# T of the first step alternating with quarters of H of the second, in a kernel for a recommender tower

## The chip, the cores and the metric

The kernel runs on all eight cores of one Trainium2 chip. Each core takes 64 of the 512 samples and holds all weights; nothing is exchanged. The metric is the device time in microseconds (us) of the slowest core.

## The reference

For each sample, 32 ids pick 32 rows of 64 numbers from 32 tables; these rows are the sample's fields x (32 fields, 64 numbers k each). Three layers of a compressed interaction network follow, and then a small dense tower:

```python
# layer i, for each sample b: all pairs of a row j of h and a field z, weighted by W_i, kept per k
nxt = einsum('bjk,bzk,ojz->bok', h, inp, W_i) + b_i
h, o = nxt[:, :64], nxt[:, 64:]      # last layer: o = nxt (128 rows)
z = concat(o of all three layers).sum over k
h = relu(concat([z, dense]) @ W_top1 + b_top1)
h = relu(h @ W_top2 + b_top2)
y = h @ W_top3
```

All is float32.

## The kernel before, in words

A core works its 64 samples off in four steps (STEPS) of 16 samples. A tile t holds two samples on the 128 partitions (64 numbers k each), so a step has 8 tiles (TILES). For one step n:

- GpSimd gathers the rows of the tables (`lookups`, line 293), four indirect DMAs a step: two halves v of the fields, each in two parts h. TensorE transposes each half (`x_transposes`, line 329; `later_fields(n)` does both halves of a later step), ScalarE copies x out of PSUM (`x_copy`, line 605; line 666 for step 0).
- VectorE multiplies pairs of fields (`pairs`, line 735) into `products`. The pairs must then stand on the partitions. In step 0 TensorE transposes them in ten units (`unit_transposes`, line 341) and ScalarE copies each (line 612). In steps 1 to 3 VectorE turns them in 32 x 32 blocks (line 761, four parts a step, semaphore `pt_ready`).
- H, the first layer's rows kept for the next, is a sum over pairs. In step 0 `h_matmuls(chunk)` (line 349) adds five chunks, two units each. In steps 1 to 3 `h_later(n)` (line 373) adds 40 columns of 32 pairs in four parts, one for each turned part, on tiles of 32 rows, in PSUM banks 4 to 7.
- H is transposed back: `h_transposes` (line 358) and `ht_copy` (line 623) in step 0, `h_turned` (line 386) and `ht_later_copy` (line 637) after it, semaphores `h_evac`, `h_tr` and `ht_ready`.
- T = the products of a tile times H: `t_matmuls` (lines 409 and 411), four matmuls a tile on quarters of the array of 64 x 64, each tile in two PSUM banks. ScalarE copies each tile (`t_copy`, line 233, semaphore `t_copied`).
- The second layer's G2 from T and W1: `g2_whole` (line 439), `g2_opening` (line 419) and `g2_mirrored` (lines 455 and 472). For step n it runs within step n+1, between the parts of T of that step.

At the end line 541 folds sums that VectorE made of the turned pairs (`first_sums`, line 778, `later_sums`, line 785), and the third layer and the dense tower follow.

All is ordered by hand: each engine runs its own list, and waits on counting semaphores. For the order around the change:

- TensorE in step 0: units 0 to 3, chunk 0, units 4 and 5, x of step 1, chunk 1, units 6 and 7, chunk 2, units 8 and 9, chunks 3 and 4, half of H's transpositions, two tiles of T, the other half, six tiles of T. Then `h_later(1)`, which waits for six copied tiles (line 366), as tiles 0, 1, 3, 4 and 5 of T lie in banks 4 to 7; then x of step 2, and `g2_whole(0)`.
- TensorE in step 1: after the last tile of T, x of step 3 (lines 529 to 531), and the end of `g2_mirrored(0)`. Then `h_later(2)`.
- GpSimd: gathers of steps 0 and 1, copies of x of step 0 into `products` (lines 304 and 305), gathers of step 2, copies of step 1, gathers of step 3, copies of steps 2 and 3. The gathers of step 3 wait for marks (line 314): the fourth of VectorE's first sums, and the first three turns of step 2 (`pt_ready` 5 to 7).
- ScalarE: in the order of TensorE's results; VectorE: products of step 0, products and turns of step 1, first sums, products and turns of step 2, later sums of step 1, and so on.
- SP (SyncE) issues the loads of weights; W1d comes in eight pieces, each with a mark (lines 259 to 261).

Of the kernel before, what the change touches and what calls it, by code (L numbers as in the profile page):

```python
# [25 lines left out]
TILES = 8  # L26
# [24 lines left out]
NU = CHUNKS * QUADS  # L51
# [3 lines left out]

T_FIRST_BANKS = (4, 6, 0, 4, 2, 6, 0, 2)
T_FIRST_REUSED = (None, None, None, 0, None, 1, 2, 4)
T_FIRST_ORDER = (0, 1, 4, 5, 2, 3, 6, 7)
# [4 lines left out]
PARTS = 4  # L63
# [31 lines left out]
def dlrm_tower(nc, ids_and_starts, table, eye, w0_pairs, w0_swapped, b1_rows, smalls, w1d, w1h, w0z_pairs, w0z_swapped,  # L95
# [3 lines left out]
    with ctx:  # L99
# [19 lines left out]
        H_sb = sb("H_sb", [P, TILES, P])  # L119
        H_T_flat = sb("H_T", [P, TILES * C])  # L120
        H_T = H_T_flat[:, :].rearrange("p (i q o) -> p i q o", q=QUADS, o=C)
# [114 lines left out]
        def _(sp):  # L236
# [22 lines left out]
            for i, mark in enumerate(((unit_evac, 6), (unit_evac, 7), (unit_evac, 8), (unit_evac, 9),  # L259
                                      (pt_ready, 1), (h_evac, 1), (pt_ready, 3), (pt_ready, 4))):  # L260
                piece(mark, W1d[:, :, :].rearrange("p z o -> p (z o)"), w1d, w1d_in, 8, i)
# [23 lines left out]
        def _(pool):  # L285
# [27 lines left out]
            field_copies(1)  # L313
            lookups(3, marks=((sums_ready, 4), (pt_ready, 5), (pt_ready, 6), (pt_ready, 7)))
            for n in range(2, STEPS):
# [8 lines left out]
        def _(pe):  # L324
# [29 lines left out]

            def h_transposes(half):
                pe.wait_ge(h_evac, half + 1)
                for i in range(2):
                    last = nc.tensor.transpose(HT_BANKS[half][:, i].rearrange("p q o -> p (q o)"),
                                               H_sb[:, 2 * half + i, :], ident[:, :])
                last.then_inc(h_tr, 1)  # L360

            def h_later(n):


                pe.wait_ge(w0r_in, 16 * Q * Q)
                pe.wait_ge(t_copied, TILES * n if n >= 2 else 6)
                for part in range(PARTS):
                    pe.wait_ge(pt_ready, PARTS * (n - 1) + part + 1)
                    for j in range(PART_COLUMNS * part, PART_COLUMNS * (part + 1)):
                        out = slice(C * (j % 2), C * (j % 2) + C)  # L370
                        for q in range(Q):
                            r = slice(32 * q, 32 * q + 32)
                            last = mm(H_LATER[out, q], W0R[r, j % Q, j // Q, :],  # L373
                                      pt_later(n)[r, j].rearrange("p t r -> p (t r)"),
                                      start=(j < 2), stop=(j >= COLUMNS - 2), tile_position=(32 * q, out.start))
                last.then_inc(h_ready, 1)

# [11 lines left out]
            def t_matmuls(n, first=0, last_t=TILES):  # L389
                if first == 0:  # L390
                    pe.wait_ge(x_copied, n + 1)
                for i in range(first, last_t):
                    if i == 0:
                        pe.wait_ge(ht_ready, 2 * n + 1)
                    elif i == (4 if n == 0 else 2):
                        pe.wait_ge(ht_ready, 2 * n + 2)
                    if n == 0:
                        if i == 2:
                            pe.wait_ge(x_evac, 3)
                        if T_FIRST_REUSED[i] is not None:  # L400
                            pe.wait_ge(t_copied, T_FIRST_REUSED[i] + 1)
                    elif i >= 3:
                        pe.wait_ge(t_copied, TILES * n + i - 2)
                    t = t_of(n, i)
# [89 lines left out]
            def units(first, last):  # L494
                for u in range(first, last):
                    unit_transposes(u)
# [3 lines left out]
            h_matmuls(0)  # L500
            units(4, 6)
            pe.wait_ge(x_evac, 1)
            later_fields(1)
            h_matmuls(1)
            units(6, 8)
            h_matmuls(2)
            units(8, NU)
            h_matmuls(3)
            h_matmuls(4)
            h_transposes(0)  # L510
            t_matmuls(0, 0, 2)
            h_transposes(1)
            t_matmuls(0, 2)

            for n in range(1, STEPS):
                h_later(n)
                if n == 1:
                    pe.wait_ge(t_copied, TILES)
                    later_fields(2)
                g2_whole(n - 1, 0, 4)  # L520
                g2_opening(n - 1)
# [79 lines left out]
        def _(act):  # L601
# [18 lines left out]

            def ht_copy(half):
                act.wait_ge(h_tr, half + 1)
                copy(H_T[:, 2 * half:2 * half + 2], HT_BANKS[half]).then_inc(ht_ready, 1)  # L623

# [25 lines left out]

            def t_copies(n, first=0, last=TILES):
                for i in range(first, last):
                    act.wait_ge(t_ready, TILES * n + i + 1)
                    t_copy(copy, n, i).then_inc(t_copied, 1)
# [9 lines left out]
            for v in range(2):  # L664
                act.wait_ge(x_tr, v + 1)
                copy(X_fields[:, 0:TILES, HF * v:HF * v + HF],
                     X_FIRST[v].rearrange("p (t f) -> p t f", f=HF)).then_inc(x_evac, 1)
            unit_copies(0, 6)
            act.wait_ge(x_tr, 3)
            x_copy(1, X_BANKS[1])  # L670
            unit_copies(6, NU)
            act.wait_ge(small_in, 16)
            h_copy()
            ht_copy(0)
            t_copies(0, 0, 1)
            ht_copy(1)
            t_copies(0, 1)
            act.wait_ge(zb_ready, 1)
# [224 lines left out]
```

## Time and profile before

| | us |
|---|---|
| three timed executions | 115.48, 123.31, 124.62 (median 123.31) |
| the profiled execution | 116.08 |
| its span on the slowest core (5) | 114.3 |
| spans of the eight cores | 111.8, 112.6, 113.8, 113.0, 113.3, 114.3, 113.2, 110.7 |
| TensorE busy (core 5) | 103.1 (90%) |
| VectorE busy | 69.9 (61%) |
| ScalarE busy | 45.2 (40%) |
| GpSimd busy | 22.5 (20%) |

The span runs from the first to the last instruction of a core; the device time has a little around it. Busy shares are means over the whole span; what a change is worth is read from its stage. PE is TensorE's matmuls, PEld its loads of weights, DVE VectorE, ACT ScalarE, POOL GpSimd, SP SyncE. In a row, "x4" is a count, and the bracket at its end is the idle time of the engine ahead of it with what ended it. PEclk is the share of TensorE's clock that was granted.

### The profile page before, as it was taken

What the parts mean: (1) busy time and instruction counts of PE and PEld (TensorE: products, weight loads), DVE (VectorE), ACT (ScalarE), POOL (GpSimd) and SP (SyncE); (2) the same over time, 40 slices, a digit from 0 to 9 for tenths busy, and PEclk for the clock granted to TensorE, in tenths of its full rate; (3) what the DMA queues carried; (4) which work ended last, traced back from release to release, by engine and by line L of the source; (5) the groups of instructions that cost most, each with busy time, mean ns of one, the idle gap of its engine ahead of it and who ended that gap; (6) DMA issues with size and microseconds to landing.
All of it is one profiled execution on the core that took longest, in us unless ns stands there. A gap on an engine that the chain in (4) does not pass through costs nothing.

```text
span 114.3 us, 3730 instructions; the slowest of 8 cores (110.7 to 114.3 us)
## 1 busy us (share of the span) xinstructions
PE 103.1 (90%) x1690; PEld 71.4 (62%) x1690; DVE 69.9 (61%) x109; ACT 45.2 (40%) x84; POOL 22.5 (20%) x31
## 2 busy tenths in 40 slices
PE   5965979789999999739999999999999999999981
PEld 2324526244777967325667967695796657988870
DVE  1078959999996999999999999990000000000111
ACT  4004354559614247715014167703217784110130
POOL 0788983600021033503100000020000002000000
PEclk9999999999999999975599999999999999999999
DMA  1611323483323022333101141633000000000000
GB/s 26 129 34 35 81 72 81 97 161 96 93 58 74 0 57 61 58 97 101 40 20 37 40 96 56 197 89 75 1 0 6 0 6 0 6 0 6 0 0 0
DMA packets 6419, 5.96 MB, mean 52 GB/s; under 512 B 1523, under 2 KB 5876, under 8 KB 6404
## 3 DMA queue, kind: packets, MB, share of 16 engines
q1 hardware_dynamic: 5892, 5.21, 17.0%
q0 software_dynamic: 512, 0.53, 3.5%
q8 instruction: 13, 0.21, 0.9%
q14 instruction: 2, 0.02, 0.1%
HBM read 5.07 MB, written 0.00 MB: 44 GB/s over the span
## 4 chain that ended last, share of the span: by engine, by line
PE 66%; DMA 8%; DVE 7%; POOL 7%; ACT 5%; issue 5%; ACTq 0%; DVEq 0%; POOLq 0%
PE psum L373 14%; PE psum L439 12%; PE psum L409 10%; PE psum L472 9%; POOL E L293 7%; DMA E<-table,row_ids 6%; DVE products L735 4%; PE psum L349 3%; PE psum L386 3%; DVE PT L761 2%; ACT T_sb L233 2%; PE psum L341 2%; PE psum L576 2%; PE psum L555 2%; DMA lookup<-ids_and_starts 1%
## 5 line engine op out<-in xcount | busy, mean ns | idle before, releaser
L735 DVE TENSOR_TENSOR products<-X 128x512 f32<-128x512 f32 (+1 forms) x64 | 27.7, 500 | 3.7 <-ACT X L605 2.4
L233 ACT COPY T_sb<-psum 128x704 f32<-128x704 f32 x32 | 22.5, 790 | 14.3 <-PE psum L411 14.3
L293 POOL DMA_INDIRECT E<-table,row_ids x16 | 16.7, 1044 | 28.2 <-DVE sums L778 10.7
L409 PE MATMUL psum<-products,H_T 64*64 64x336 f32 x128 | 20.5, 447 | 0.8 <-ACT H_T L623 0.6
L411 PE MATMUL psum<-products,H_T 64*64 64x336 f32 x128 | 20.5, 447 | 0.0
L439 PE MATMUL psum<-T_sb,W1d 128*64 128x256 f32 (+3 forms) x256 | 19.3, 303 | 0.0
L793 DVE TENSOR_TENSOR G_sb<-psum,G_part 128x128 f32<-128x128 f32 x2 | 0.5, 286 | 28.5 <-ACT G_part L648 28.5
L761 DVE STREAM_TRANSPOSE PT<-products 128x1280 f32<-128x1280 f32 x12 | 17.7, 1496 | 0.0
L439 PEld LDWEIGHTS psum<-T_sb,W1d 128*64 128x64 f32 x256 | 14.7, 137 | 3.6 <-issue 0.9
L785 DVE TENSOR_REDUCE sums_later<-PT 128x40 f32<-128x1280 f32 x12 | 16.8, 1473 | 0.0
L373 PE MATMUL psum<-PT,W0R 32*64 32x256 f32 x480 | 16.2, 414 | 0.1
L373 PEld LDWEIGHTS psum<-PT,W0R 32*64 32x64 f32 x480 | 12.0, 146 | 4.3 <-issue 3.1
L472 PE MATMUL psum<-T_sb,W1d 64*64 64x128 f32 (+2 forms) x384 | 13.7, 284 | 0.0
L409 PEld LDWEIGHTS psum<-products,H_T 64*64 64x64 f32 x128 | 8.8, 133 | 7.1 <-ACT T_sb L233 0.8
L472 PEld LDWEIGHTS psum<-T_sb,W1d 64*64 64x64 f32 x384 | 11.0, 140 | 2.4 <-issue 0.2
L320 POOL TENSOR_TENSOR G_sb<-G_sb,G_part 128x256 f32<-128x256 f32 x3 | 2.4, 810 | 41.7 <-ACT G_part L648 41.7
L630 ACT ACTIVATE H_sb<-psum,half_b 128x512 f32<-128x512 f32 x6 | 3.8, 684 | 13.9 <-PE psum L373 13.9
L411 PEld LDWEIGHTS psum<-products,H_T 64*64 64x64 f32 x128 | 8.7, 133 | 0.0
L612 ACT COPY PT<-psum 128x512 f32<-128x512 f32 x10 | 5.4, 589 | 4.6 <-PE psum L341 4.6
L329 PE MATMUL psum<-ident,E 128*128 128x128 f32 x8 | 2.5, 329 | 4.9 <-DMA E<-table,row_ids 4.9
L341 PEld LDWEIGHTS psum<-ident,products 128*128 128x128 f32 x40 | 4.4, 142 | 3.6 <-DVE products L735 2.6
L481 PE MATMUL psum<-zeros 128*128 128x512 bf16 x13 | 5.1, 579 | 1.2 <-DVE zeros L717 1.2
(72 smaller groups left out, 81.8 us busy)
## 6 DMA issues: line engine op xcount, KB each, us to landing
W1d<-w1d SPq DMA_DIRECT2D x8, 128.0 KB, 3.3
W2c<-w2c SPq DMA_DIRECT2D x8, 128.0 KB, 2.3
W0R<-W0T SPq DMA_DIRECT2D x16, 40.0 KB
W1h<-w1h SPq DMA_DIRECT2D x4, 128.0 KB, 2.7
Wt<-wt SPq DMA_DIRECT2D x4, 128.0 KB
E<-table,row_ids POOLq DMA_INDIRECT x16, 3.0
Wt_z<-wt_z SPq DMA_DIRECT2D x1, 256.0 KB
W0T<-w_pairs SPq DMA_DIRECT2D x1, 160.0 KB, 3.1
```

The costliest lines, as they stand in the source:

```text
L233: return copy(T_slots[:, :, first:first + 2], t_bank(n, i).rearrange("p h c -> p c h"))
L293: nc.gpsimd.indirect_dma_start(out=E[:, n, v, K * h:K * h + K], out_offset=None, in_=table, in_offset=bass.IndirectOffsetOnAxis(ap=row_ids ...
L341: last = nc.tensor.transpose(bank[:, P * i:P * i + P], pairs, ident[:, :])
L373: last = mm(H_LATER[out, q], W0R[r, j % Q, j // Q, :], pt_later(n)[r, j].rearrange("p t r -> p (t r)"), start=(j < 2), stop=(j >= COLUMNS ...
L409: mm(out[0:C, HF:SLOTS], weights, products[r, n % 2, t, CROSSES:PRODUCTS], start=True, stop=True, tile_position=(C * h, 0))
L411: last = mm(out[C:P, 0:HF + PAIRS], weights, products[r, n % 2, t, 0:HF + PAIRS], start=True, stop=True, tile_position=(C * h, C))
L439: last = mm(whole[C * v:C * v + C, smp * 4 * a:], W1d[:, HF * v + k, :], T[:, row + 4 * a:row + HF, :], start=(k == 0), stop=(k == HF - 1) ...
L472: last = mm(out[C * served:C * served + C, 0:smp * 4 * a], W1d[half, HF * served + k, :], moving, start=False, stop=(k == HF - 1), tile_po ...
L612: copy(part, bank).then_inc(unit_evac, 1)
L735: return tt(out, x[:, :, z0:z0 + nz].unsqueeze(3).broadcast_to(shape), x[:, :, y0:y0 + ny].unsqueeze(2).broadcast_to(shape), ALU.mult)
L761: nc.vector.transpose(pt_later(n)[:, PART_COLUMNS * part:PART_COLUMNS * (part + 1)].rearrange("p j t r -> p t j r"), products[:, n % 2, :, ...
L785: nc.vector.reduce_sum(sums_later[:, columns, TILES * (n - 1):TILES * n], pt_later(n)[:, columns], axis=mybir.AxisListType.X).then_inc(sum ...
```

## The change

T of step 0 is put into banks 0 to 3 alone: even tiles in banks 0 and 1, odd ones in banks 2 and 3. Each tile from the third on waits until the tile two before it is copied. Both halves of H's transpositions come ahead of T, and ScalarE's copies of them too. TensorE then runs two tiles of T and one part (ten columns, 40 of line 373's 160 matmuls) of H of step 1, four times; the wait of `h_later(1)` for copied tiles is gone.

x of step 1 is transposed after units 6 and 7, not after units 4 and 5, and ScalarE copies it after unit 7. x of step 2 is transposed after the first 16 matmuls of `g2_whole(0)`, not ahead of them. The gathers of step 3 get other marks: the first, third and fifth of VectorE's first sums, and the second H_T copy of step 1 (`ht_ready` 4). Three of the last four pieces of W1d get other marks.

```diff
-T_FIRST_BANKS = (4, 6, 0, 4, 2, 6, 0, 2)
-T_FIRST_REUSED = (None, None, None, 0, None, 1, 2, 4)
+T_FIRST_BANKS = (0, 2, 0, 2, 0, 2, 0, 2)
...
             for i, mark in enumerate(((unit_evac, 6), (unit_evac, 7), (unit_evac, 8), (unit_evac, 9),
-                                      (pt_ready, 1), (h_evac, 1), (pt_ready, 3), (pt_ready, 4))):
+                                      (unit_evac, 10), (h_evac, 1), (t_copied, 1), (pt_ready, 2))):
                 piece(mark, W1d[:, :, :].rearrange("p z o -> p (z o)"), w1d, w1d_in, 8, i)
...
-            lookups(3, marks=((sums_ready, 4), (pt_ready, 5), (pt_ready, 6), (pt_ready, 7)))
+            lookups(3, marks=((sums_ready, 1), (sums_ready, 3), (sums_ready, 5), (ht_ready, 4)))
...
-            def h_transposes(half):
-                pe.wait_ge(h_evac, half + 1)
-                for i in range(2):
-                    last = nc.tensor.transpose(HT_BANKS[half][:, i].rearrange("p q o -> p (q o)"),
-                                               H_sb[:, 2 * half + i, :], ident[:, :])
-                last.then_inc(h_tr, 1)
+            def h_transposes():
+                for half in range(2):
+                    pe.wait_ge(h_evac, half + 1)
+                    for i in range(2):
+                        last = nc.tensor.transpose(HT_BANKS[half][:, i].rearrange("p q o -> p (q o)"),
+                                                   H_sb[:, 2 * half + i, :], ident[:, :])
+                    last.then_inc(h_tr, 1)
 
-            def h_later(n):
+            def h_later(n, first=0, last_part=PARTS):
                 pe.wait_ge(w0r_in, 16 * Q * Q)
-                pe.wait_ge(t_copied, TILES * n if n >= 2 else 6)
-                for part in range(PARTS):
+                if n >= 2:
+                    pe.wait_ge(t_copied, TILES * n)
+                for part in range(first, last_part):
                     pe.wait_ge(pt_ready, PARTS * (n - 1) + part + 1)
...
-                last.then_inc(h_ready, 1)
+                if last_part == PARTS:
+                    last.then_inc(h_ready, 1)
...
-                    elif i == (4 if n == 0 else 2):
+                    elif i == (2 if n else 1):
                         pe.wait_ge(ht_ready, 2 * n + 2)
-                    if n == 0:
-                        if i == 2:
-                            pe.wait_ge(x_evac, 3)
-                        if T_FIRST_REUSED[i] is not None:
-                            pe.wait_ge(t_copied, T_FIRST_REUSED[i] + 1)
-                    elif i >= 3:
-                        pe.wait_ge(t_copied, TILES * n + i - 2)
+                    if n == 0 and i == 0:
+                        pe.wait_ge(x_evac, 3)
+                    banks = 3 if n else 2
+                    if i >= banks:
+                        pe.wait_ge(t_copied, TILES * n + i - banks + 1)
...
             units(4, 6)
+            h_matmuls(1)
+            units(6, 8)
             pe.wait_ge(x_evac, 1)
             later_fields(1)
-            h_matmuls(1)
-            units(6, 8)
             h_matmuls(2)
             units(8, NU)
             h_matmuls(3)
             h_matmuls(4)
-            h_transposes(0)
-            t_matmuls(0, 0, 2)
-            h_transposes(1)
-            t_matmuls(0, 2)
+            h_transposes()
+            for part in range(PARTS):
+                t_matmuls(0, 2 * part, 2 * part + 2)
+                h_later(1, part, part + 1)
 
             for n in range(1, STEPS):
-                h_later(n)
+                if n > 1:
+                    h_later(n)
+                g2_whole(n - 1, 0, 4)
                 if n == 1:
-                    pe.wait_ge(t_copied, TILES)
                     later_fields(2)
-                g2_whole(n - 1, 0, 4)
                 g2_opening(n - 1)
...
-            unit_copies(0, 6)
+            unit_copies(0, 8)
             act.wait_ge(x_tr, 3)
             x_copy(1, X_BANKS[1])
-            unit_copies(6, NU)
+            unit_copies(8, NU)
             act.wait_ge(small_in, 16)
             h_copy()
-            ht_copy(0)
-            t_copies(0, 0, 1)
-            ht_copy(1)
-            t_copies(0, 1)
+            ht_copy()
+            t_copies(0)
```

ScalarE's `ht_copy` and `t_copies` lose their arguments accordingly: `ht_copy` copies both halves, `t_copies(n)` all eight tiles.

## Rows read from the trace of the kernel before

**Rows 1.** Spans and mean granted clock of the cores.

```profile
core 3: 113.0 us, clock 1.000
...
core 5: 114.3 us, clock 0.970
```

**Rows 2.** TensorE in order of time, core 5: start us, us, engine, line, shape, [idle before].

```profile
50.42 0.47 PE L329 MATMUL psum<-ident,E 128*128 128x128 f32 x1 [2.60 <-DMA E<-table,row_ids]
```

**Rows 3.** The chain that ended last, core 5: start us, us, what.

```profile
50.89 2.13 PE psum L472 x24
53.02 6.35 PE psum L373 x160
...
72.77 0.98 PE psum L472 x24
```

**Rows 4.** Windows, core 5: busy us (count) by engine, PEclk, DMA share, GB/s.

```profile
47.50:53.00 5.50, 2.90 (x37) 1.65 (x34) 5.50 (x5) 2.50 (x5) 1.02 (x4) 0.72 0.38 104
...
59.30:73.80 14.50, 14.45 (x258) 10.78 (x250) 14.50 (x17) 7.64 (x12) 0.00 (x0) 1.00 0.30 86
```

**Rows 5.** TensorE in order of time, core 5, end of step 0's transpositions.

```profile
15.68 0.33 PE L329 MATMUL psum<-ident,E 128*128 128x128 f32 x1 [0.84 <-DMA E<-table,row_ids]
...
16.95 1.09 PE L341 MATMUL psum<-ident,products 128*128 128x128 f32 x8
...
20.00 1.94 PE L349 MATMUL psum<-PT,W0T 128*64 128x512 f32 x8
```

**Rows 6.** TensorE in order of time, core 5, T and H, 23 to 43 us.

```profile
23.57 0.46 PE L409 MATMUL psum<-products,H_T 64*64 64x336 f32 x1 [0.55 <-ACT H_T L623]
...
28.49 0.49 PE L409 MATMUL psum<-products,H_T 64*64 64x336 f32 x1 [0.20 <-ACT T_sb L233]
...
29.22 4.57 PE L373 MATMUL psum<-PT,W0R 32*64 32x256 f32 x160
...
34.09 1.95 PE L439 MATMUL psum<-T_sb,W1d 128*64 128x256 f32 x16
...
40.70 0.49 PE L409 MATMUL psum<-products,H_T 64*64 64x336 f32 x1
...
42.45 0.61 PE L455 MATMUL psum<-X,b_sb 64*64 64x128 f32 x8
```

**Rows 7.** VectorE in order of time, core 5.

```profile
16.45 3.31 DVE L735 TENSOR_TENSOR products<-X 128x512 f32<-128x512 f32 x8 [1.31 <-ACT X L605]
...
25.96 2.90 DVE L761 STREAM_TRANSPOSE PT<-products 128x1280 f32<-128x1280 f32 x2
...
35.52 3.31 DVE L735 TENSOR_TENSOR products<-X 128x512 f32<-128x512 f32 x8 [1.06 <-ACT X L605]
...
44.74 2.90 DVE L761 STREAM_TRANSPOSE PT<-products 128x1280 f32<-128x1280 f32 x2
```

**Rows 8.** ScalarE in order of time, core 5.

```profile
25.61 4.86 ACT L233 COPY T_sb<-psum 128x704 f32<-128x704 f32 x7
...
38.02 0.37 ACT L637 COPY H_T<-psum 128x256 f32<-128x256 f32 x1 [0.52 <-PE psum L386]
```

**Rows 9.** GpSimd, core 5: the last gather of step 3; landings of all gathers.

```profile
46.52 0.94 POOL L293 DMA_INDIRECT E<-table,row_ids  x1 [1.88 <-DVE PT L761]
...
DMA to landing us min/median/max: 2.4/3.0/3.9
```

**Rows 10.** TensorE and VectorE in order of time, core 3.

```profile
15.95 1.08 PE L349 MATMUL psum<-PT,W0T 128*64 128x512 f32 x4 [0.79 <-ACT PT L612]
...
50.88 0.33 PE L329 MATMUL psum<-ident,E 128*128 128x128 f32 x1 [2.47 <-DMA E<-table,row_ids]
...
52.27 4.57 PE L373 MATMUL psum<-PT,W0R 32*64 32x256 f32 x160
...
76.54 1.11 PE L373 MATMUL psum<-PT,W0R 32*64 32x256 f32 x29 [1.21 <-issue]
...
17.18 3.31 DVE L735 TENSOR_TENSOR products<-X 128x512 f32<-128x512 f32 x8 [1.85 <-ACT X L605]
```

More of the change, by code:

```diff
@@ L619, in h_copy, with ht_copy @@
                                          bias=small[:, B0:B0 + 1]).then_inc(h_evac, 1)
-            def ht_copy(half):
-                act.wait_ge(h_tr, half + 1)
-                copy(H_T[:, 2 * half:2 * half + 2], HT_BANKS[half]).then_inc(ht_ready, 1)
+            def ht_copy():
+                for half in range(2):
+                    act.wait_ge(h_tr, half + 1)
+                    copy(H_T[:, 2 * half:2 * half + 2], HT_BANKS[half]).then_inc(ht_ready, 1)
             def h_later_copy(n):
@@ L649, in g2_copy, with t_copies @@
                          g2_banks(n)[1][:, cols * part:cols * (part + 1)]).then_inc(g2_copied, 1)
-            def t_copies(n, first=0, last=TILES):
-                for i in range(first, last):
+            def t_copies(n):
+                for i in range(TILES):
                     act.wait_ge(t_ready, TILES * n + i + 1)
```

## Prediction

> **What bounds the kernel now.** I read the spans and clocks of the cores first. The slowest, core 5, takes 114.3 us at a mean granted clock of 0.970, while core 3 takes 113.0 us at 1.000, so a little of the time is clock and most is not [rows 1]. The profiled execution took 116.08 us, 1.78 us around that span. The three timed executions took 115.48, 123.31 and 124.62 us; the profiled one is 7.23 us below their median. The sum is made against 116.08, and the 1.78 us are taken as unchanged.
>
> Next, TensorE in order of time. It works with hardly a gap from 23 us on, except in one place: after the first transposition of x of step 3, which begins at 50.42 - 2.60 - 0.33 = 47.49 us, it sits 2.60 us until the gathered rows of the second half land [rows 2]. The chain of waits shows what follows: 24 matmuls of line 472 in 2.13 us, which take 0.98 us at the same place one step later, and 160 of line 373 in 6.35 us against 4.57 us [rows 3, 6]. The windows give the reason: the granted clock is 0.72 in that stretch, a mean over both levels, 2.4 and 1.2 GHz, and back at 1.00 from 59.3 us on [rows 4]. The engine had been idle before it fell. Idling alone doesn't decide it: core 3 sat 2.47 us at that place and kept 1.00 [rows 1, 10]. So the place costs 2.6 us of idling on core 5 and (2.13 - 0.98) + (6.35 - 4.57) = 2.93 us of clock. From 59.3 to 73.8 TensorE is busy 14.45 of 14.50 us [rows 4]: there only fewer matmuls would help. VectorE is just as full up to there, but TensorE doesn't wait for it.
>
> **Step 1's fields (x of step 1) two units later.** Today TensorE transposes them after units 4 and 5, and waits 0.84 us for gathered rows [rows 5]. The wait began at 14.84, after the first of the two transpositions, so units 4 and 5 were done by some 14.6 us. Put behind chunk 1 of H (0.97 us, half of the 1.94 us row) and units 6 and 7 (1.09 us), the transpositions come at 14.6 + 2.1 = 16.7 us, after that landing: the wait goes, and H is complete some 0.85 us earlier, at 21.1 instead of 21.94 us [rows 5]. The price is VectorE's. ScalarE now copies units 6 and 7 ahead of x, until 17.3 us, and x until 17.7 us, so step 1's products start at 17.75 instead of 16.45 us, 1.3 us later, and each of their four turns with them: the third ends at 27.41 + 1.3 = 28.7, the fourth at 28.86 + 1.3 = 30.2 us [rows 7]. GpSimd's copies of the same x move too; nobody needs them before the T of step 1 at 40 us.
>
> **T of step 0 and quarters of H of step 1 in turn.** No matmul is added. With T in banks 0 to 3 alone, line 373's sums in banks 4 to 7 need no longer wait for six copies of T. H's transpositions now stand together ahead of the first T, with the second half's wait on ScalarE. From H complete to the first T it took 23.57 - 21.94 = 1.63 us [rows 5, 6]; that the second transpositions stand there too, while ScalarE copies, I cost at nothing, as their 0.44 us fit beside the copies, so the first T comes at 22.7 us. A tile of T takes 1.75 / 3 = 0.58 us [rows 6], a quarter of line 373 4.57 / 4 = 1.14 us. A change of tile shape is seen once: the last tile and the change take 29.22 - 28.49 = 0.73 us, so the change costs about 0.15 us, and at least nothing; I take 0.1 us, as weights load ahead. Seven changes stand where one stood. Pair by pair: T until 23.8, quarter until 25.05; 26.25, 27.5; 28.7, 30.0 (it needs the third turn of 28.7: nothing to spare); 31.2, 32.45 us (fourth turn 30.2: 1.1 us to spare). ScalarE's copy takes 4.86 / 7 = 0.69 us [rows 8], two in 1.4 us against 2.4 us for a pair of tiles with its quarter, so the two pairs of banks don't stall TensorE. Line 373 ended at 29.22 + 4.57 = 33.79; gain 1.35 us with the 0.85 us above. Were every change free it would be 1.9 us; at 0.44 us each, the length of a whole matmul, about -0.7 us, a loss.
>
> The Trainium skill (TensorEngine Tiling (Array Packing), Key Properties) says that a change of tiling mode drains TensorE. Read as a wait for the whole matmul in flight, six more changes would cost 2.6 us and the forecast would be 113.5 us. The 0.73 us row speaks for the smaller price.
>
> **Fields of step 2 behind 16 matmuls of line 439.** The same work in another order. They would be copied at 32.45 + 1.95 + 0.4 + 0.4 = 35.2 us [rows 6]. VectorE had waited 1.06 us for them and started at 35.52 us; now its first sums, moved by 1.3 us, hide them: they end at 34.46 + 1.3 = 35.8 us, so it starts 0.3 us later [rows 7]. The second half of H's turning waits for that copy too; it stands behind line 419 and the first half, which cover its 0.4 us. Without that cover the edit would cost those 0.4 us.
>
> **Gathers of step 3.** This is the edit that pays. Their last mark is now the end of the second H_T copy, at 38.39 us before [rows 8], about 37 us after the shift, instead of a turn of step 2 that let it go at 46.52 us [rows 9]. GpSimd takes 1 us, the longest landing is 3.9 us [rows 9], so the rows are there at 42 us. TensorE wants them at 47.49 - 1.35 = 46.1 us: 4 us to spare. Copies of fields stand behind the gathers on GpSimd and gain from it. The stretch from 47.49 to 53.02 us, 5.5 us, shrinks to two transpositions and 0.98 us, 1.45 us: 4.05 us less. With no idling before it I expect 1.00 granted, so line 373 takes 4.57 us: 1.78 us less. What is late next? The fourth turn of step 2, ready at 47.64 + 0.3 us [rows 7]; its quarter is wanted at 47.5 + 3.4 = 50.9 us. It isn't.
>
> **W1d's loads** have earlier marks. The last is the second turn of step 1, over when the third begins, at 25.96 + 1.3 = 27.3 us at the latest; with 1 us allowed for its issue and the gathers' longest landing, 3.9 us, it is there at 32.2 us. The matmuls that need it come at 32.5 instead of 34.09 us [rows 6, 7, 9]: nothing.
>
> **The sum.** Core 5: 114.3 - 1.35 - 4.05 - 1.78 = 107.1 us. On core 3 less can be gained [rows 10]. Its clock never fell. ScalarE copied its units late, so TensorE waited for that copy, not for rows, and began chunk 1 at 15.95 us. Two units, two transpositions and the copies put step 1's products at 15.95 + 0.97 + 1.09 + 0.4 + 0.6 = 19.0 instead of 17.18 us. H is no earlier, and the alternation ends only some 0.55 us sooner. The stretch from 50.88 - 2.47 - 0.33 = 48.08 to 52.27 us loses 4.2 - 1.4 = 2.8 us. That gives 113.0 - 0.55 - 2.8 = 109.7 us, which includes a pause of 1.21 us within line 373 of step 3 that its row puts down to issue. Five other cores have it as well, shorter or as long; on core 5 it would make 108.3 us. The time is the slowest core's: 109.7 + 1.78 = **111.5 us**.
>
> The Trainium skill (Runtime: NRT & Kernel Launch, Instruction fetch mechanics) says that a sequencer streams its instructions in blocks through a DMA queue of its own, at a cost mostly hidden. By that the pause would be near 0, and the time 110.3 us. The 1.21 us row stands against it.
>
> **Rivals.**
> 1. *VectorE becomes the bound.* The third turn has nothing to spare on core 5. If x of step 1 comes 1.5 us later than I think, TensorE idles 1.5 us inside the alternation, and the clock may fall there as it did: 1.5 + 2.93 = 4.4 us, 115.9 us. Against it: pairs of turns take 2.90 us in both steps [rows 7].
> 2. *The change doesn't do what it says*: the rows of step 3 still come after TensorE wants them, by 2.6 us. Only the 1.35 us remain: 114.7 us. Against it are the 4 us to spare.
> 3. *Slower: the granted clock falls without idling*, because eight cores now work without the pause. On core 5, 5.55 us of work took 8.48 us in the disturbed stretch, 0.53 us more for each us of work. The place would be the steps after 47 us; from 4.6 / 0.53 = 8.7 us of such work on, the gain is gone, and one step's worth, 14.5 us, costs 7.7 us: 119.2 us. For it: the two longer timed executions, which this trace doesn't explain. Against it: 1.00 granted over 14.45 busy us [rows 4].
>
> **How the numbers follow.** About 2% can be told from no change here. Forecast 0.72, rival 1 0.12, rival 2 0.06, rival 3 0.10. The forecast's own range is 107.8 us (core 5 without pause, changes free, 106.5 + 1.78, and 0.5 us for my estimates ahead of the first T) to 113.5 us (a whole matmul lost at each change). Its tails and the rivals carry the range upward. Since two of three timed executions lie 7.2 and 8.5 us above the profiled one, and a measurement may hold such ones, it ends at 111.5 + 7.8 = 119.3 us, where rival 3 lies too. Faster by over 2% is most of the forecast and a part of the first two rivals, 0.76; within 2% the rest of those, 0.15; slower 0.09.
>
> **What would show it.** Right: no wait for rows in front of the second transposition of step 3, granted 1.00 from 23 to 66 us on all cores, 160 matmuls of line 373 of step 2 in 4.6 us starting near 47.5 us on core 5, four groups of 40 of them in step 1, the last ending near 32.5 us. Wrong: gaps in front of the third or fourth group with VectorE's turn as releaser, tiles of T spaced wider than 0.6 us, or 0.72 granted somewhere without a wait before it.

## The result, and the profile after

The changed kernel takes 112.2 us, the median of ten executions (111.59 to 114.43); the kernel before, on the same chip, 119.75 us (114.89 to 124.62). Executions in which the cores of a die ran at a lower granted clock are left out of the ratio, which is 0.9705, 95% interval 0.9663 to 0.9747: 3.0% faster. The forecast was 111.5 us. Against the profiled execution of before, 116.08 us, it said 3.9% less; against the median of the three times shown, 123.31 us, 9.6% less, and that comparison didn't hold: five of the ten executions of before now lie at 114.9 to 116.3 us.

The profiled execution took 112.39 us, 1.8 us around its span. Spans and clocks of the cores, answering to [rows 1]:

```profile
core 0: 110.6 us, clock 1.000
...
core 3: 109.5 us, clock 0.996
core 4: 109.3 us, clock 1.000
core 5: 109.3 us, clock 1.000
```

Core 5 lost 5.0 us and core 3 3.5 us; core 0, which the forecast had not followed, is now the last. The windows of core 5 over the alternation, the stretch of [rows 4] and the later one:

```profile
22.70:34.50 11.80, 11.77 (x226) 5.96 (x228) 11.80 (x16) 6.19 (x9) 1.41 (x2) 1.00 0.50 98
47.50:53.00 5.50, 5.50 (x166) 4.06 (x164) 5.50 (x5) 3.47 (x7) 1.26 (x3) 1.00 0.25 74
...
59.30:73.80 14.50, 14.44 (x370) 11.26 (x366) 14.50 (x17) 6.34 (x10) 0.73 (x1) 1.00 0.25 70
```

TensorE is busy 5.50 of 5.50 us where it was busy 2.90, and the granted clock, the value ahead of the DMA share, is 1.00 where it was 0.72. TensorE in order of time on core 5, answering to [rows 2, 3, 5 and 6] (line 375 is line 373 of before, 328 is 329, 440 is 439, 473 is 472):

```profile
16.86 0.38 PE L328 MATMUL psum<-ident,E 128*128 128x128 f32 x2
...
21.78 0.80 PE L359 MATMUL psum<-ident,H_sb 128*128 128x128 f32 x4 [0.64 <-ACT H_sb L618]
...
26.76 1.52 PE L375 MATMUL psum<-PT,W0R 32*64 32x256 f32 x40
28.22 0.49 PE L410 MATMUL psum<-products,H_T 64*64 64x336 f32 x1
...
32.91 1.52 PE L375 MATMUL psum<-PT,W0R 32*64 32x256 f32 x40
34.37 1.95 PE L440 MATMUL psum<-T_sb,W1d 128*64 128x256 f32 x16
36.25 0.44 PE L328 MATMUL psum<-ident,E 128*128 128x128 f32 x2
...
48.03 0.44 PE L328 MATMUL psum<-ident,E 128*128 128x128 f32 x2
48.40 1.21 PE L473 MATMUL psum<-T_sb,W1d 64*64 64x192 f32 x24
49.53 5.19 PE L375 MATMUL psum<-PT,W0R 32*64 32x256 f32 x160
```

No transposition of x waits (no bracket at 16.86, 36.25 and 48.03). But the alternation ends at 34.4 us, later than the 33.79 us of before and far from the forecast 32.45: a quarter holds TensorE for 28.22 - 26.76 = 1.46 us, not 1.14. VectorE and GpSimd on core 5, answering to [rows 7 and 9]:

```profile
18.00 3.61 DVE L735 TENSOR_TENSOR products<-X 128x512 f32<-128x512 f32 x8 [2.62 <-ACT X L606]
...
27.54 2.90 DVE L761 STREAM_TRANSPOSE PT<-products 128x1280 f32<-128x1280 f32 x2
...
37.13 3.57 DVE L735 TENSOR_TENSOR products<-X 128x512 f32<-128x512 f32 x8 [1.09 <-ACT X L606]
```

```profile
39.21 1.04 POOL L292 DMA_INDIRECT E<-table,row_ids  x1 [1.95 <-ACT H_T L639]
```

The chain of core 0 has two pauses in it. Quarters begin at 28.02 and 31.57, 3.55 us apart, where 25.27 and 28.02 are 2.75 apart; and 160 matmuls of step 2 fall into 157 and 3:

```profile
25.27 1.45 PE psum L375 x40
...
28.02 1.45 PE psum L375 x40
...
31.57 1.45 PE psum L375 x40
...
50.94 4.49 PE psum L375 x157
55.43 0.64 PE psum L375 x3
```

### The profile page after: what moved, and what is told of

It is laid out like the page before. It is cut to its first block, busy times and chain, and to the rows that moved or that the text cites. A ratio compares the mean times of both kernels' runs of the same rounds, so it can differ in the third digit from the quotient of the medians.

```text
span 110.6 us, 3732 instructions; the slowest of 8 cores (108.4 to 110.6 us)
## 1 busy us (share of the span) xinstructions
PE 102.7 (93%) x1690; PEld 70.4 (64%) x1690; DVE 69.3 (63%) x109; ACT 45.4 (41%) x84; POOL 21.9 (20%) x31
## 4 chain that ended last, share of the span: by engine, by line
PE 86%; DMA 4%; issue 3%; POOL 3%; ACT 2%; DVE 1%; DVEq 0%; ACTq 0%
PE psum L440 17%; PE psum L410 17%; PE psum L375 14%; PE psum L473 10%; PE psum L340 5%; PE psum L389 5%; PE psum L348 4%; POOL E L292 3%; DMA E<-table,row_ids 2%; PE psum L577 2%; PE psum L456 2%; PE psum L556 2%; DMA lookup<-ids_and_starts 2%; ACT PT L613 2%; PE psum L412 1%
## 5 line engine op out<-in xcount | busy, mean ns | idle before, releaser
L735 DVE TENSOR_TENSOR products<-X 128x512 f32<-128x512 f32 (+1 forms) x64 | 27.1, 494 | 7.0 <-issue 4.1
L412 PE MATMUL psum<-products,H_T 64*64 64x336 f32 x128 | 21.4, 448 | 0.1
L410 PE MATMUL psum<-products,H_T 64*64 64x336 f32 x128 | 20.7, 448 | 0.1
L375 PEld LDWEIGHTS psum<-PT,W0R 32*64 32x64 f32 x480 | 11.5, 131 | 4.7 <-issue 3.2
L473 PE MATMUL psum<-T_sb,W1d 64*64 64x128 f32 (+2 forms) x384 | 12.7, 272 | 0.0
L473 PEld LDWEIGHTS psum<-T_sb,W1d 64*64 64x64 f32 x384 | 10.5, 135 | 2.1 <-issue 0.2
L482 PE MATMUL psum<-zeros 128*128 128x512 bf16 x13 | 5.6, 619 | 1.2 <-DVE zeros L717 1.2
L348 PE MATMUL psum<-PT,W0T 128*64 128x512 f32 x20 | 5.4, 618 | 1.0 <-ACT PT L613 1.0
```

The source lines that it names most:

```text
L348: last = mm(H_BANK[C * quad:C * quad + C], W0T[:, chunk, :], PT[:, chunk, 4 * quad:4 * quad + 4, :].rearrange("p t k -> p (t k)"), start=f ...
L375: last = mm(H_LATER[out, q], W0R[r, j % Q, j // Q, :], pt_later(n)[r, j].rearrange("p t r -> p (t r)"), start=(j < 2), stop=(j >= COLUMNS ...
L410: mm(out[0:C, HF:SLOTS], weights, products[r, n % 2, t, CROSSES:PRODUCTS], start=True, stop=True, tile_position=(C * h, 0))
L412: last = mm(out[C:P, 0:HF + PAIRS], weights, products[r, n % 2, t, 0:HF + PAIRS], start=True, stop=True, tile_position=(C * h, C))
L473: last = mm(out[C * served:C * served + C, 0:smp * 4 * a], W1d[half, HF * served + k, :], moving, start=False, stop=(k == HF - 1), tile_po ...
L735: return tt(out, x[:, :, z0:z0 + nz].unsqueeze(3).broadcast_to(shape), x[:, :, y0:y0 + ny].unsqueeze(2).broadcast_to(shape), ALU.mult)
```

## The experiments

Theory A: the gathers' marks earn all of the gain, and the alternation costs. Theory B: the alternation gains too, as forecast. "The stage" below is the time from H complete to the end of the first 160 matmuls of H of a later step: 11.85 us before on all eight cores, and 12.63 us in the changed kernel on cores without a pause in it.

**The marks alone** in the kernel before.

```
-            lookups(3, marks=((sums_ready, 4), (pt_ready, 5), (pt_ready, 6), (pt_ready, 7)))
+            lookups(3, marks=((sums_ready, 1), (sums_ready, 3), (sums_ready, 5), (ht_ready, 4)))
```

> The kernel before with the new marks of the gathers of step 3 and nothing else of the change. Theory A (the marks earn everything, the alternation costs about 1 us): no wait for rows in front of x of step 3, granted clock 1.00 throughout, line 373 of step 1 still ends near 33.8 us on a core like 5, and the time is 111.2 to 112.2 us, no slower than the changed kernel (112.2). Theory B (the alternation and the moved x of step 1 earn a part of it): 113 to 114.5 us, 1 us or more above the changed kernel.

114.23 us (112.18 to 120.32, seven executions), the kernel before 117.81 us on that chip, too scattered for an interval. The median lies where Theory B put it and the lowest execution where Theory A did, so the time decides nothing. In the profiled execution core 7 completed H at 24.45 us, some 2 us after the others, and on cores 4 to 7 the stage has pauses (13.0 to 13.6 us). The stages say more: cores 0 to 3 keep 11.85 us, and on all eight 15.20 us pass from its end to H of step 2, against 17.4 to 19.2 us before. TensorE on core 0 there:

```profile
47.24 0.44 PE L329 MATMUL psum<-ident,E 128*128 128x128 f32 x2
47.61 1.21 PE L472 MATMUL psum<-T_sb,W1d 64*64 64x192 f32 x24
48.74 4.59 PE L373 MATMUL psum<-PT,W0R 32*64 32x256 f32 x160
```

Both transpositions stand together. In core 0's chain of waits the 24 matmuls take 1.14 us and the 160 take 4.5, against 2.13 and 6.35 us in [rows 3], and from 46 to 62 us the granted clock is 1.00 on all eight cores: one edit removes the wait and the clock's fall behind it.

**The old marks** in the changed kernel, the same two lines exchanged.

> The changed kernel with the old marks of the gathers of step 3. Theory A: TensorE waits 2 to 4 us again for rows in front of x of step 3 and the granted clock falls behind that wait on some cores: 116 to 118 us. Theory C (the wait is hidden, since TensorE comes to that place 1 us later than before and the clock falls only by chance): under 113.5 us.

119.47 us (118.38 to 121.59), ratio 1.0187 (1.0119 to 1.0256): slower than before by 1.2 to 2.6%, and above the expected 116 to 118 us. The chain and the windows of core 1:

```profile
47.33 4.54 DMA E<-table,row_ids
...
52.38 2.13 PE psum L473 x24
54.51 5.54 PE psum L375 x160
```

```profile
47.00:62.00 15.00, 10.65 (x211) 6.68 (x205) 15.00 (x21) 4.68 (x9) 2.74 (x6) 0.77 0.33 66
62.00:75.00 13.00, 12.94 (x254) 10.14 (x261) 13.00 (x13) 6.92 (x12) 0.00 (x0) 1.00 0.31 81
```

The wait is back and longer, as VectorE's turns, which the old marks wait for, come later in the changed kernel; 24 matmuls take 2.13 us again. The wait is 2.5 to 4.4 us long on the eight cores. With the old marks, the rest of the change is a loss.

**No alternation**: the changed kernel with T and H in the old order, with the old banks and waits. The core of the edit:

```
-            h_transposes()
-            for part in range(PARTS):
-                t_matmuls(0, 2 * part, 2 * part + 2)
-                h_later(1, part, part + 1)
+            h_transposes(0)
+            t_matmuls(0, 0, 2)
+            h_transposes(1)
+            t_matmuls(0, 2)
+            h_later(1)
```

> The changed kernel with T of step 0 and H of step 1 in the old order, banks and waits; x of step 1 and 2, the gathers and the loads as changed. Theory A (a change of tile shape costs about 0.22 us, and there are six more): from H of step 0 complete to line 375's end of step 1 the stretch falls from 12.6 to 13.4 us back to about 11.9 us, and the time from 112.2 to 111.0 us. Theory B (the alternation hides ScalarE's copies and earns): the stretch grows by 0.5 us or more and the time is 112.7 us or above.

114.12 us, ratio 0.9676 (0.9601 to 0.9751), which doesn't tell it from the changed kernel. The time lies where Theory B put it, but the stage is 11.82 to 11.85 us on cores 0 to 3, as Theory A said. So it ran again beside the changed kernel on one chip:

> The changed kernel itself, as a control on the chip of the next three. Both theories: about 0.97 of the kernel before. H complete to the end of line 375's first 160 matmuls 12.6 us without a pause and up to 13.4 us with one, 1.45 us for a quarter of them, 15.1 us from there to the next 160.

> The changed kernel without its alternation, beside the changed kernel on one chip. Theory A (the marks of the gathers earn all, the alternation costs): H complete to the end of the first 160 matmuls of H of a later step 11.84 us, so 0.8 us below the changed kernel on every core, and 0.8 to 1.6 us less in all, a ratio to the kernel before of 0.956 to 0.963 where the changed kernel has 0.97. Theory B (the alternation gains what the earlier start of step 1's H gives it): 0.5 us longer than the changed kernel in all, 0.975.

111.85 us (111.59 to 114.47) against 112.61 us (111.73 to 116.7) for the changed kernel, whose stage is 12.64 us on all eight cores. The stage without alternation is 11.82 us on cores 0 to 3, but 12.63 to 12.68 on cores 4 to 7, where line 373 has a pause in it; those cores end last, so the 0.76 us between the medians can't come from this stage: on them it is as long in both kernels. In the profiled executions core 4 gained 0.6 us by an earlier H and 0.8 us by a shorter pause in H of step 2. On no core does the alternation shorten its stage by more than 0.04 us, so Theory B falls; that it costs 0.8 us is shown on cores 0 to 3 only, and not that it costs the kernel time. What the alternation does is seen on core 0, first without it, then in the changed kernel:

```profile
23.00 0.46 PE L410 MATMUL psum<-products,H_T 64*64 64x336 f32 x1 [0.55 <-ACT H_T L625]
...
27.88 0.49 PE L410 MATMUL psum<-products,H_T 64*64 64x336 f32 x1 [0.17 <-ACT T_sb L233]
...
28.61 4.58 PE L373 MATMUL psum<-PT,W0R 32*64 32x256 f32 x160
```

```profile
22.56 0.46 PE L410 MATMUL psum<-products,H_T 64*64 64x336 f32 x1
...
23.86 1.52 PE L375 MATMUL psum<-PT,W0R 32*64 32x256 f32 x40
25.31 0.49 PE L410 MATMUL psum<-products,H_T 64*64 64x336 f32 x1
...
26.60 1.52 PE L375 MATMUL psum<-PT,W0R 32*64 32x256 f32 x40
```

Eight tiles of T in a row take 28.61 - 23.00 = 5.61 us, paced by ScalarE's copies of 0.69 us [rows 8]; in pairs 4 x (23.86 - 22.56) = 5.2 us. That gains 0.4 us. The quarters take 4 x 1.45 = 5.80 us in place of 4.58: that loses 1.2 us.

**Halves and single tiles.** Is it the change of tile shape that costs? Four tiles of T and two quarters in turn make three changes; one tile of T and pieces of 4 columns (32 matmuls) or 1 column (8 matmuls) in turn make fifteen.

```
-            for part in range(PARTS):
-                t_matmuls(0, 2 * part, 2 * part + 2)
-                h_later(1, part, part + 1)
+            for part in range(0, PARTS, 2):
+                t_matmuls(0, 2 * part, 2 * part + 4)
+                h_later(1, part, part + 2)
```

```
+                    columns = range(PART_COLUMNS * part, PART_COLUMNS * (part + 1))
+                    if of_two is not None:
+                        columns = columns[4:] if of_two else columns[:4]
...
+            for i in range(TILES):
+                t_matmuls(0, i, i + 1)
+                h_later(1, i // 2, i // 2 + 1, i % 2)
```

> Four tiles of T and two quarters of H in turn, three changes of tile shape in place of seven. If each change costs about 0.2 us (12.63 us with seven, 14.02 us with fifteen): 12.63 - 4 x 0.2 = 11.8 us from H complete to the end of the first 160 matmuls, and as four tiles of T in two pairs of banks wait for ScalarE's copies of 0.69 us each, some 0.2 us more, 12.0 us. If a quarter is slow for its banks (sums in banks 4 to 7 beside T in 0 to 3) and not for the changes: 12.6 us as before, with 1.45 us for each 40 matmuls.

> The changed kernel with one tile of T and an eighth of line 375 (16 or 24 matmuls) in turn, so 15 changes of tile shape in place of 7, with the same matmuls. Theory A (each change costs 0.2 to 0.25 us): the stretch from the first T to line 375's end of step 1 grows by 8 x 0.22 = 1.8 us and the time to about 114 us. Rival (the stretch is long because of ScalarE's copies, the turns or pauses put down to issue, not because of the changes): within 0.4 us of the changed kernel's 112.2 us.

The stage is 12.51 to 12.53 us with three changes on cores 0 to 3, 12.64 with seven, and 14.02 us with fifteen, which at first looks like a price for each change, though with three changes 12.0 us were expected. In all 112.65 us, and 114.84 to 123.71 us (four executions, the lower two 114.84 and 115.05). The pieces themselves (line 375, and 378 in the second kernel), in the chains of core 0, three changes first:

```profile
26.14 2.34 PE psum L375 x80
...
29.27 0.78 ACT T_sb L232
```

```profile
23.59 1.05 PE psum L378 x32
...
25.37 0.59 PE psum L378 x8
```

Line 373's loop has 20 columns of 32 pairs, five in a quarter, and each column is eight matmuls of the trace; the 40 and ten given in the descriptions of the kernel and of the change are wrong. Ten columns take 2.34 us, next to nothing above half of 4.57; there TensorE pays in waits for ScalarE's copies. Nor are the banks to blame, as these are the same. One column takes 0.59 us, 2.6 times its share of 4.57 / 20 = 0.23. A price for a change explains neither. Line 373 sends even columns to one half of the output partitions and odd ones to the other. If two columns lie side by side, a pair takes 2 x 0.23 = 0.46 us, and so does one alone. The last of a quarter's five columns has nothing beside it: 3 x 0.46 = 1.37 us. In the old order the next quarter's first column stood there. The starts of the single matmuls fit: on core 0 of the changed kernel a quarter's 40 start in six rounds 0.22 to 0.27 us apart, four rounds of eight, then, for the last column, two of four. An edit tested it next.

**Even pieces**: 4, 6, 4 and 6 columns, with as many changes and the same turns waited for.

```
-                    for j in range(PART_COLUMNS * part, PART_COLUMNS * (part + 1)):
+                    columns = range(PART_COLUMNS * part - part % 2 * odd,
+                                    PART_COLUMNS * (part + 1) - (1 - part % 2) * odd)
+                    for j in columns:
...
-                h_later(1, part, part + 1)
+                h_later(1, part, part + 1, 1)
```

> The changed kernel with pieces of 4, 6, 4 and 6 columns in place of four quarters of 5: as many changes of tile shape (seven), the same turns waited for. Consecutive columns go to the two halves of the output partitions in turn, and two columns side by side take 2 x 4.57 / 20 = 0.46 us. Theory P (a quarter of five costs three such times, 1.37 us, as its last column has nothing beside it; a change of shape costs only some 0.08 us): pieces of 4 and 6 columns take 1.0 and 1.45 us, the four together 4.9 in place of 5.8 us, and from H complete to the end of the alternation it is 11.75 in place of 12.64 us; the time falls by 0.9 us, ratio 0.963. Theory C (each change of tile shape costs some 0.2 us): pieces of 1.22 and 1.68 us, 12.64 us in all, no change of the time.

> Control: the changed kernel. 12.64 us from H complete to the end of the alternation, 1.45 us for each quarter, 112.2 to 112.6 us.

The chain of core 0 (line 377 is line 373 of before):

```profile
24.25 1.05 PE psum L377 x32
...
26.59 1.48 PE psum L377 x48
...
29.96 1.05 PE psum L377 x32
...
32.30 1.48 PE psum L377 x48
```

5.06 us in place of 5.80, and a stage of 11.92 to 11.94 us on four cores, against 12.64 us in the control. Six columns take about as long as five did. 0.74 of the 1.2 us was the odd column; 1.05 - 0.92 = 0.13 and 1.48 - 1.37 = 0.11 us stay with each piece, about what the forecast took for a change. Theory C falls. The 0.9 us that were expected in the time aren't seen: 112.85 us against 113.45 us, ratios 0.9689 (0.9566 to 0.9813) and 0.9676 (0.9519 to 0.9832). The time of the slowest core, with its start and its pauses, doesn't tell them apart.

The Trainium skill (TensorEngine Tiling (Array Packing), Key Properties) says that different tiles can load weights and multiply in parallel; by that rule a lone column fills half of the tiles, and the 0.59 and 1.45 us rows agree. Its rule that a change of mode drains TensorE agrees with the 0.11 to 0.13 us left, far from the whole matmul of 0.44 us which the forecast had weighed.

**Fields of step 1 early**, after units 4 and 5 as before, in the changed kernel.

```
+            pe.wait_ge(x_evac, 1)
+            later_fields(1)
             h_matmuls(1)
             units(6, 8)
-            pe.wait_ge(x_evac, 1)
-            later_fields(1)
...
-            unit_copies(0, 8)
+            unit_copies(0, 6)
...
-            unit_copies(8, NU)
+            unit_copies(6, NU)
```

> The changed kernel with the fields of step 1 at their old place, after units 4 and 5. By the prediction's first step: on cores where the rows are late (0.84 us of waiting on core 5 before) H is complete 0.5 to 0.85 us later, on the others at the same time; VectorE's products of step 1 start 1.3 to 1.9 us sooner. As nothing waits for VectorE in the changed kernel, all of the 0.5 to 0.85 us stands in the time of such cores: 112.7 us against 112.2. The rival: VectorE's start is what makes the fields of step 2 and its products late, and the time falls by up to 0.6 us.

112.36 us against 112.61 us in the changed kernel on that chip: the same. TensorE on core 0:

```profile
14.66 0.27 PE L328 MATMUL psum<-ident,E 128*128 128x128 f32 x1
15.22 0.33 PE L328 MATMUL psum<-ident,E 128*128 128x128 f32 x1 [0.29 <-DMA E<-table,row_ids]
```

H is complete at 21.48 us there, against 20.98 us in the control: the 0.5 us is real where rows are the late thing. Cores 4 to 7, which ended last on that chip, complete H at 21.5 to 22.3 us, in the control at 22.3 to 23.2: there a later start and ScalarE's copies of units decide, not the rows, and the edit's worth doesn't reach the time. The rival isn't borne out: products of step 1 start at 15.99 us in place of 17.84 on core 0, and the alternation ends 0.5 us later all the same.

**The pauses put down to issue**, in which TensorE waits for nothing that the profile shows. Across these kernels those of H lie near the 131st of 160 matmuls of step 3 and among the last five of step 2, from nothing to 1.5 us. Over all traces of this case there are 61 places in H of steps 2 and 3 where two neighbouring matmuls start more than 0.45 us apart, and each ends 1.2 to 1.7 us after a 16 KB block of the DMA queue for instructions (q8) has landed. The worst was in the kernel with three changes, on core 4: TensorE there, then that queue's packets, MB and share from 53.4 to 54.5 us (from 49 to 53.4 it had none), then from 49 to 53.4 us on core 3, which had no pause.

```profile
49.88 4.57 PE L375 MATMUL psum<-PT,W0R 32*64 32x256 f32 x158
55.92 0.59 PE L375 MATMUL psum<-PT,W0R 32*64 32x256 f32 x2 [1.48 <-issue]
```

```profile
q8 instruction: 1, 0.02, 5.5%
```

```profile
q8 instruction: 1, 0.02, 2.1%
```

On core 4 the block came after 53.4 us, on core 3 before. Weights were loading in that stretch on both, so W1h, W2c and the tower's weights got other marks (the tower's other three likewise):

```
-            for i, mark in enumerate(((pt_ready, 5), (pt_ready, 6), (pt_ready, 7), (pt_ready, 8))):
+            for i, mark in enumerate(((sums_ready, 5), (pt_ready, 5), (pt_ready, 5), (pt_ready, 6))):
...
-            for i, mark in enumerate(((sums_ready, CHUNKS + 1), (sums_ready, CHUNKS + 2), (sums_ready, CHUNKS + 3),
-                                      (sums_ready, CHUNKS + 4), (pt_ready, 9), (pt_ready, 10), (pt_ready, 11),
-                                      (pt_ready, 12))):
+            for i, mark in enumerate(((w0z_ready, 1), (w0z_ready, 1), (w0z_ready, 1), (w0z_ready, 1),
+                                      (pt_ready, 9), (pt_ready, 9), (pt_ready, 9), (pt_ready, 9))):
...
-                piece((sums_ready, CHUNKS + 8 + i), Wt2[:, :, :].rearrange("p a n -> p (a n)"), wt2, tower_in, 4, i)
+                piece((sums_ready, CHUNKS + 12), Wt2[:, :, :].rearrange("p a n -> p (a n)"), wt2, tower_in, 4, i)
```

> The kernel without alternation, with the loads of W1h, W2c and the tower's weights at other marks, so that none of them should be under way at 50 to 56 us and at 68 to 73 us, where TensorE's pauses put down to issue lie (at about the 130th of 160 matmuls of H of step 3 and near the last of step 2; an instruction block of the DMA queue for instructions lands 1.3 to 1.5 us before each pause ends). Theory F (the block comes late because weights are on the DMA engines): H of steps 2 and 3 takes 4.6 us on every core, against 4.57 to 5.8 and 4.8 to 5.3 us in the kernel without alternation, and the time falls by 0.6 to 1.2 us below it. Rival: the block comes late for another reason, and pauses of 0.3 to 1.2 us stay at the same matmuls; the time is the same within 0.3 us.

> The changed kernel with the same other marks for W1h, W2c and the tower's weights. Theory F: H of steps 2 and 3 takes 4.6 us on every core, against up to 5.8 us, and the time falls by 0.6 to 1.2 us, to about 111.5 us; the 12.64 us from H complete to the end of the alternation stay. Rival: the pauses stay, 112.5 us.

> The control of the two kernels with other marks for loads: the changed kernel without its alternation again. About 111.9 us; 11.8 us from H complete to the end of the first 160 matmuls on cores without a pause there; H of steps 2 and 3 4.57 to 5.8 us.

113.8, 112.76 (ratio 0.9608, 0.9522 to 0.9694) and 113.77 us (0.9667, 0.9555 to 0.9779): the expected 0.6 to 1.2 us don't show in the time, as in each profiled execution one core completed H some 2 to 4 us after most others. The stages are clear. On core 4, weights moved 0.65 MB between 48 and 56 us without alternation and with the old marks, and nothing with the new ones. H of step 2 without alternation takes at most 4.60 us on 16 of 24 cores with the old marks (three runs), and on 24 of 24 with the new (three runs). With alternation it is 6 of 32 with the old (three runs of the changed kernel and the one with early fields), and 7 of 8 with the new. H of step 3 improves less, 4.58 to 5.4 us against up to 6.1. So Theory F holds for step 2; for step 3 a part of the pause stays open.

The kernel without alternation, with these marks, ran twice more, the second time beside even pieces with the same marks:

> The kernel without alternation and with the other marks of the weights' loads, once more, for its time against the kernel before. Adding the stages: 0.8 us less than the changed kernel between H complete and the end of the first 160 matmuls of H, and 0.3 to 1 us less for pauses in H of steps 2 and 3, so 110.5 to 111.3 us and a ratio of 0.955 to 0.963. If the slowest core's start decides instead, 112 us and 0.97.

> The same with the other marks of the loads of W1h, W2c and the tower's weights. Theory P: 11.75 us from H complete to the end of the alternation, 4.6 us for H of steps 2 and 3, 111.2 us or less, the same as the kernel without alternation with these marks (111.3 us) or faster by 0.1 us. Theory C: 112.1 us.

> Control of even_quiet: no alternation, the other marks of the loads. 11.8 us from H complete to the end of the first 160 matmuls of H on cores without a pause there, 111.3 us.

The first took 111.32 us, six executions between 110.92 and 111.61, without an interval against before (123.34 us on that chip). The changed kernel, on other chips, had medians of 112.2 to 113.45 us and never less than 111.59, so this version is likely the faster by some 1%. Cores 4 to 7 end last in it with a stage of 12.64 to 12.77 us, no shorter than the changed kernel's, so what the time gained there is pauses of step 2 and not the 0.8 us of the stage, as had been expected. The other two took 114.63 (110.58 to 130.59) and 113.4 us (111.11 to 115.08); that spread leaves open whether even pieces beat no alternation. Their stages are 11.94 against 11.84 us on cores without a pause there, and 11.9 to 12.6 against 12.7 us on cores 4 to 7, which end last.

## Why the prediction was right and where it was wrong

The forecast took 116.08 - 111.5 = 4.6 us off the profiled execution; 116.08 - 112.39 = 3.7 us came off. The steps in turn:

**Step 1's fields**: held on core 5. H complete at 21.1 us forecast, and at 21.14 us (21.78 - 0.64); VectorE's products at 18.00 us for 17.75. It isn't general: on core 3 H came 0.57 us earlier where none was forecast, and on cores 1 and 2 it came 0.96 and 0.60 us later than before.

**The alternation: the step that failed.** The term was "a quarter of line 373 4.57 / 4 = 1.14 us". It takes 1.45 us, because an odd number of columns cut off by T leaves half of the output partitions empty for the time of one column: 0.23 of the 0.31 us, and 4 x 0.23 = 0.9 us that the sum did not have. From the first T to the end, 9.75 us were forecast and 11.05 came without a pause; the other 0.4 us are changes of shape and of pairs of T, a little above their 0.1 us each (0.11 to 0.13 left with even pieces; a pair of T 1.30 us for 1.16 + 0.1). The rest was sized well: the first T at 22.7 us (22.73 on core 5), no wait for a turn (the third turn ends near 29 us, its quarter begins at 30.17). With 0.66 us of a pause in the third pair, 32.45 became 34.4 us. A gain of 0.5 us over H's earlier start turned into a loss of 0.8 us.

**Step 2's fields**: no cost, as forecast, but the products start at 37.13 us for 35.8, with 1.09 us of waiting that the forecast had gone, since x was copied 2 us late behind the alternation. Nothing waited for VectorE.

**The gathers of step 3**: held. The mark came at 38.9 us and not 37, for the same reason, and 4 us of slack took it in. The stretch from the transpositions to H of step 2 is 49.53 - 48.03 = 1.5 us, forecast 1.45, at a granted clock of 1.00. **W1d**: nothing waits, as forecast.

**The pause kept at 1.21 us** did not stay in its place: core 3 had 0.4 us in step 2 and 0.6 us in step 3, core 0 0.8 and 0.6 us in the alternation and in step 2. The Trainium skill (Runtime: NRT & Kernel Launch, Instruction fetch mechanics) says that the sequencer fetches blocks of 16 KiB with a DMA queue of its own, mostly hidden; such blocks are in these traces, and the 1.48 us row shows one that wasn't hidden while weights loaded.

**The sum.** Core 5 came to 109.3 us for 107.1: 1.3 for the alternation, 0.66 and 0.62 us for pauses in it and in step 2, less 0.3 us for a shorter one in step 3. Core 3, whose time the forecast was, came to 109.5 for 109.7, but by errors that cancel: the alternation ended 0.8 us late and step 2 had 0.4 us more, step 3 had 1.3 less. That 111.5 lies so near 112.2 us is in part luck. Core 0 decides, with H complete 1.2 us after core 5 because ScalarE's copies of units were late, and two pauses.

**The rivals.** VectorE did not become the bound; the marks did what they say; the clock did not fall without idling: it is 1.00 in all windows of the changed kernel. From 23 to 66 us it was 1.00 on all eight cores, as forecast. Core 3's mean of 0.996 comes from its last 4.5 us (0.91), in which TensorE has waits. The median of 123.31 us was a poor base for a gain in per cent (9.6% said, 3.0% measured), and the upper end of the range had been drawn from those executions.

## What to carry to other kernels

Before a group of matmuls is cut into pieces, look how its members lie side by side on the array: price a piece by the fullest half, not by its share of the whole, and cut at even numbers. Give a gather a mark early enough that its rows land before TensorE wants them; here one line removed the wait and the clock's fall, and the alternation added nothing. When a pause put down to issue stands at the same instruction in every run, look at the instruction queue and at what loads beside it.

## What the runs showed of the hardware that was not expected

A lone column of eight matmuls takes 0.59 us, ten together 2.34 us. A 16 KB block of instructions that lands late goes with a stop of TensorE of up to 1.5 us, and weights loading at that time make it likelier (H of step 2 of the changed kernel free of it on 7 of 8 cores without them, on 6 of 32 with them). The length of a wait for rows did not decide whether the granted clock fell: it fell on core 6 of the kernel before after 1.70 us (0.89 from 47 to 62 us), and stayed at 1.00 on core 3 after 2.47 us [rows 10] and on core 5 with the old marks after 3.32 us.
